# Two batches of one-hots per instruction, a destination copy over 16 rows, and 56 expert tiles in a graph and expert network

### What does this kernel compute?

```python
def conv(x, src, dst, W_l, b_l, W_r):
    summed = segment_sum(x[src], dst, num_segments=6250)
    deg = segment_sum(ones_like(dst), dst, num_segments=6250)
    return (summed / maximum(deg, 1)[:, None]) @ W_l + b_l + x @ W_r

def reference(x, src, dst, ...):          # x (6250, 256) float32; src, dst (206250,) int32
    n = layernorm(x)
    h = relu(conv(n, src, dst, W1_l, b1, W1_r))
    x = x + conv(h, src, dst, W2_l, b2, W2_r)
    n = layernorm(x)
    top_w, top_i = top_k(n @ Wg + bg, 2)
    w = sum(one_hot(top_i, 8) * softmax(top_w)[..., None], axis=1)
    for e in range(8):                    # W1 (8, 256, 1024), W2 (8, 1024, 256)
        out += w[:, e:e+1] * (gelu(n @ W1[e] + b1[e]) @ W2[e] + b2[e])
    return x + out
```

### What does the change do?

- The copy of every 128th destination has 1616 elements instead of 1613, written as 16 rows of 101.
- One pair of VectorE instructions makes the one-hots of two batches (8 blocks of 128 and of 98 columns instead of 4), the ring has eight slots instead of four, and VectorE waits for and releases two slots at a time. The buffer of the one-hots grows to hold them. The mean of a tile is placed behind batches 2 and 3 instead of behind batch 3, the rectifier behind 12 and 13 instead of behind 12.
- The number of expert tiles is (6272 * 2 + 8 * 255) // 256 = 56 instead of 49 + 8 = 57, and every engine's loop over them ends on an odd tile.

```diff
--- before.py
+++ after.py
@@ -46,12 +46,13 @@
 FW = 448
 KW = GRP * NT
 KSTEP = 4
-COARSE = -(-(N_EDGES + WINX) // P)
+COARSE = 16 * -(-(N_EDGES + WINX) // (16 * P))
 E_ROWS = COARSE + 8
 EPAD = E_ROWS * P
 ECH = -(-N_EDGES // P)
 DST_PAD = 8191
-RING = 4
+RING = 8
+WIDE = 2
 XSCALE = 1024.0
 EPS = 1e-5
 
@@ -60,7 +61,8 @@
 HC = H // P
 FT = 256
 CAPR = NPAD + FT
-NF = NPAD * 2 // FT + NE
+NF = (NPAD * 2 + NE * (FT - 1)) // FT
+assert NF % 2 == 0
 QT = 7
 NX = NT // QT
 EARLY = 3
@@ -173,7 +175,8 @@
         assert NQ * SUB * (2 * WIN + WINX) + SUB * FW <= 2 * 6656 and E_ROWS <= SUB * FW
         assert 5 * COARSE <= NQ * SUB * (2 * WIN + WINX) and FW <= COARSE
 
-        onehots = sb("onehots", [P, 2 * NQ * SUB * WIN], F16)
+        onehots = sb("onehots", [P, RING * SUB * (P + KW)], F16)
+        assert RING * SUB * (P + KW) >= 2 * NQ * SUB * WIN
         oh1 = part(onehots, 0, RING * SUB * P).rearrange("p (r s n) -> p r s n", r=RING, s=SUB)
         oh2 = part(onehots, RING * SUB * P, RING * SUB * KW).rearrange("p (r s n) -> p r s n", r=RING, s=SUB)
         key = [part(onehots, k * NQ * SUB * WIN, NQ * SUB * WIN, F16, GP).rearrange("p (q s w) -> p q s w", q=NQ, s=SUB)
@@ -403,8 +406,9 @@
         @block.sync
         def _(sp):
             with nc.allow_non_contiguous_dma(reason="every 128th destination"):
-                sp.dma_start(coarse_d.rearrange("(n a) -> n a", a=1),
-                             edges[0:COARSE * P * 2].rearrange("(n a) -> n a", a=2 * P)[:, 0:1]).then_inc(s_coarse_raw, 16)
+                sp.dma_start(coarse_d.rearrange("(q n a) -> q n a", q=16, a=1),
+                             edges[0:COARSE * P * 2].rearrange("(q n a) -> q n a", q=16, a=2 * P)[:, :, 0:1]
+                             ).then_inc(s_coarse_raw, 16)
 
             def load_pair(e, k):
 
@@ -589,10 +593,11 @@
                     sp.wait_ge(s_add[slot], added)
                     load_meta(f, slot)
             step(1, 1)
-            with sp.Fori(1, (NF - 1) // 2) as i:
+            with sp.Fori(1, NF // 2 - 1) as i:
                 step(2 * i, 0, 32 * i)
                 step(2 * i + 1, 1, 32 * i)
-            step(NF - 1, 0, 32 * ((NF - 1) // 2), load=False)
+            step(NF - 2, 0, 32 * (NF // 2 - 1))
+            step(NF - 1, 1, 32 * (NF // 2 - 1), load=False)
 
 
         @block.gpsimd
@@ -756,7 +761,6 @@
             with pool.Fori(1, NF // 2) as i:
                 add(2 * i, 0, 32 * i)
                 add(2 * i + 1, 1, 32 * i + 32)
-            add(NF - 1, 0, 32 * (NF // 2))
             for i in range(2):
                 pool.wait_ge(s_add[i], 32 * even(NF)[i])
 
@@ -936,11 +940,10 @@
                         xt_copy(f + 1, 1 - slot)
             xt_copy(0, 0)
             step(0, 0, first=True)
-            with act.Fori(0, (NF - 3) // 2) as i:
+            with act.Fori(0, NF // 2 - 1) as i:
                 step(2 * i + 1, 1)
                 step(2 * i + 2, 0)
-            step(NF - 2, 1)
-            step(NF - 1, 0, nxt=False)
+            step(NF - 1, 1, nxt=False)
 
 
         @block.tensor
@@ -1225,13 +1228,14 @@
             turn_rows(0, 0, 16, first=True)
             step(0, 0, 16, prev=False, first=True)
             step(1, 1, 32, second=True)
-            with pe.Fori(1, (NF - 1) // 2) as i:
+            with pe.Fori(1, NF // 2 - 1) as i:
                 step(2 * i, 0, 16 * i + 16)
                 step(2 * i + 1, 1, 16 * i + 32)
-            step(NF - 1, 0, nxt=False)
+            step(NF - 2, 0, 16 * (NF // 2))
+            step(NF - 1, 1, nxt=False)
             e = pe.snap(before, min_val=0, max_val=NE - 1)
             for c in range(HC - LAG, HC):
-                output(NF - 1, c, 0, e)
+                output(NF - 1, c, 1, e)
 
 
         @block.vector
@@ -1386,16 +1390,16 @@
 
             def onehots_of(u, slot, j, first=False):
                 if not first:
-                    dve.wait_ge(s_cnt, BPT * u + j - RING + 1)
+                    dve.wait_ge(s_cnt, BPT * u + j - RING + WIDE)
 
                 for k, (oh, ids, width) in enumerate(((oh1, iota, P), (oh2, iotak, KW))):
-                    half = [P, SUB, width // 2, 2]
+                    half = [P, WIDE * SUB, width // 2, 2]
                     last = dve.tensor_tensor(
-                        oh[:, j % RING, :, :].rearrange("p s (n a) -> p s n a", a=2),
+                        oh[:, j % RING:j % RING + WIDE, :, :].rearrange("p r s (n a) -> p (r s) n a", a=2),
                         ids[:, :].rearrange("p (s n a) -> p s n a", s=1, a=2).to_broadcast(half),
-                        keyt[slot][:, k, j * SUB:(j + 1) * SUB, :].rearrange("p s (n a) -> p s n a", n=1
-                                                                             ).to_broadcast(half), ALU.is_equal)
-                last.then_inc(s_oh, 1)
+                        keyt[slot][:, k, j * SUB:(j + WIDE) * SUB, :].rearrange("p s (n a) -> p s n a", n=1
+                                                                                ).to_broadcast(half), ALU.is_equal)
+                last.then_inc(s_oh, WIDE)
 
             def mean(p, slot, layer):
 
@@ -1421,12 +1425,12 @@
 
                 if build:
                     start_tile(t + 1, 1 - slot)
-                for j in range(BPT):
+                for j in range(0, BPT, WIDE):
                     if build:
                         onehots_of(t + 1, 1 - slot, j)
-                    if post and j == M_AT:
+                    if post and j == M_AT - M_AT % WIDE:
                         mean(t - 1, 1 - slot, 0)
-                    if post and j == H_AT:
+                    if post and j == H_AT - H_AT % WIDE:
                         relu(t - 1)
 
             def general(t, layer):
@@ -1453,13 +1457,13 @@
             base = ch.start + ch.n
             with dve.If(bad < 1):
                 start_tile(0, 0)
-                for j in range(BPT):
+                for j in range(0, BPT, WIDE):
                     onehots_of(0, 0, j, first=j < RING)
 
                 start_tile(1, 1)
-                for j in range(BPT):
+                for j in range(0, BPT, WIDE):
                     onehots_of(1, 1, j)
-                    if j == 1:
+                    if j == 0:
                         conv_scales()
                     if j in (4, 6, 8, 10):
                         conv_weights(j // 2 - 2)
@@ -1706,15 +1710,16 @@
             step(1, 1)
             step(2, 0)
             step(3, 1, stored=32)
-            with dve.Fori(2, (NF - 1) // 2) as i:
+            with dve.Fori(2, NF // 2 - 1) as i:
                 step(2 * i, 0, stored=32 * i - 32)
                 step(2 * i + 1, 1, stored=32 * i)
-            step(NF - 1, 0, nxt=False, stored=32 * ((NF - 1) // 2) - 32)
+            step(NF - 2, 0, stored=32 * (NF // 2 - 2))
+            step(NF - 1, 1, nxt=False, stored=32 * (NF // 2 - 1))
             ep = expert_of(NF - 1)
             for h in range(2):
-                y_bias(NF - 1, 0, h, ep, 32 * ((NF - 1) // 2))
+                y_bias(NF - 1, 1, h, ep, 32 * (NF // 2 - 1))
             for h in range(2):
-                y_weight(NF - 1, 0, h)
+                y_weight(NF - 1, 1, h)
 
 
 # ---- launch: one core; inputs and outputs as the reference has them, rows of zeros behind the
```

### What does the profiler show before the change?

The page is one execution under the profiler, slowest core; times in us unless marked ns, Lnnn a source line. Parts: engine busy times, 40 slices in busy tenths (PEclk is TensorE's granted clock), DMA queues, the critical chain, the costliest instruction groups (busy, mean ns, idle before and its releaser), DMA issues.

```text
span 2427.7 us, 65747 instructions
## 1 busy us (share of the span) xinstructions
PE 2091.7 (86%) x21273; PEld 1829.3 (75%) x21274; DVE 1652.8 (68%) x5046; ACT 1050.4 (43%) x1951; POOL 677.4 (28%) x539
## 2 busy tenths in 40 slices
PE   0006999987777999999999999999759999999997
PEld 0005888876666888888888888888648999999996
DVE  0698777789999877854444444444447778787776
ACT  0345666643333555533333333333324444444443
POOL 0350000048888100002223222323313232322223
PEclk9999999999998999999999999999979999999999
DMA  1732444435545222226454444454473332333232
GB/s 0 176 109 60 171 175 154 152 149 200 186 179 192 97 106 106 106 75 229 153 167 149 167 149 165 151 166 150 138 198 51 47 50 49 48 48 48 48 48 39
DMA packets 136794, 294.37 MB, mean 121 GB/s; under 512 B 48574, under 2 KB 108606, under 8 KB 123438
## 3 DMA queue, kind: packets, MB, share of 16 engines
q1 hardware_dynamic: 91422, 209.39, 26.8%
q0 software_dynamic: 36096, 78.00, 12.9%
q10 hardware_dynamic: 9232, 6.44, 0.9%
HBM read 164.57 MB, written 129.22 MB: 121 GB/s over the span
## 4 chain that ended last, share of the span: by engine, by line
PE 72%; DVE 14%; issue 5%; another core or an unknown queue 3%; DMA 2%; ACT 2%; SPq 0%; POOL 0%; DVEq 0%; ACTq 0%; POOLq 0%
PE bank L975 34%; PE bank L1186 12%; PE bank L1202 11%; DVE onehots L1393 6%; PE bank L1002 5%; PE bank L966 5%; PE bank L988 1%; PE bank L985 1%; PE bank L1173 1%; DMA arena<-split_d 1%; ACT arena L801 1%; DVE work L1280 1%; DVE sel L1555 1%; DVE work L1264 1%
## 5 line engine op out<-in xcount | busy, mean ns | idle before, releaser
L975 PE MATMUL bank<-arena 128*128 128x256 f16 x9604 | 1231.8, 275 | 0.0
L975 PEld LDWEIGHTS bank<-arena 128*128 128x128 f16 x9604 | 894.7, 98 | 95.9
L847 ACT ACTIVATE arena<-bank 128x392 f16<-128x392 f32 x784 | 382.5, 498 | 387.4 <-PE bank L966 380.0
L1393 DVE TENSOR_TENSOR onehots<-iota,keyt 128x512 f16<-128x512 f16 x784 | 381.7, 487 | 41.0 <-PE bank L966 24.3
L933 ACT ACTIVATE work<-bank,eb1T,cc 128x256 f32<-128x256 f32 x456 | 257.2, 564 | 336.2 <-PE bank L1186 335.4
L1186 PE MATMUL bank<-work,arena 128*128 128x256 f16 x2736 | 374.7, 274 | 1.1 <-DVE work L1658 1.1
L1202 PE MATMUL bank<-arena,work 128*128 x2736 | 372.7, 273 | 0.0
L966 PE MATMUL bank<-onehots 128*128 128x98 f16 x3136 | 278.2, 212 | 92.7 <-DVE onehots L1393 70.1
L1393 DVE TENSOR_TENSOR onehots<-iotak,keyt 128x392 f16<-128x392 f16 x784 | 331.2, 422 | 0.0
L966 PEld LDWEIGHTS bank<-onehots 128*128 128x128 f16 x3136 | 216.9, 101 | 147.7 <-DVE onehots L1393 70.1
L700 POOL DMA_INDIRECT xs_d<-onehots,posi x98 | 98.7, 1007 | 736.1 <-DVE msum L1579 721.2
(11 more groups left out here) (193 smaller groups left out, 1977.6 us busy)
## 6 DMA issues: line engine op xcount, KB each, us to landing
adj_d<-arena SPq DMA_DIRECT2D x47, 1568.0 KB, 6.0
arena<-adj_d SPq DMA_DIRECT2D x47, 1568.0 KB, 6.5
arena<-in_L_ffn_W SPq DMA_DIRECT2D x32, 512.0 KB, 6.0
work<-in_L_ffn_W POOLq DMA_DIRECT2D x32, 512.0 KB, 4.2
split_d<-work POOLq DMA_DIRECT2D x32, 512.0 KB, 2.9
work<-xs_d SPq DMA_DIRECT2D x57, 256.0 KB, 2.7
arena<-split_d POOLq DMA_DIRECT2D x5, 2048.0 KB, 10.9
arena<-in_x SPq DMA_DIRECT2D x7, 896.0 KB, 5.3
```

Of the source, the lines that this page charges most:

```text
L847: act.activation(view.rearrange("p a (s n) -> p a s n", n=GRP), cps[j % 2][:, 0:SUB * KW].rearrange("p (s a n) -> p a s n", s=SUB, n=GRP), ...
L975: last = pe.matmul(into[:, 0:D], adj[slot][:, a * P:(a + 1) * P], table[:, a, h * D:(h + 1) * D], start=(a == 0 and h == 0), stop=(a == NT ...
L1393: last = dve.tensor_tensor(oh[:, j % RING, :, :].rearrange("p s (n a) -> p s n a", a=2), ids[:, :].rearrange("p (s n a) -> p s n a", s=1, ...
```

### How long did it take before?

| | |
|---|---|
| time, median of 3 | 2436.64 us (2434.07 to 2438.84) |
| the profiled execution's own time | 2429.34 us |
| its span | 2427.7 us |
| mean granted TensorE clock | 0.977 of full speed |
| TensorE busy | 2091.7 us (86%) |
| VectorE busy | 1652.8 us (68%) |
| ScalarE busy | 1050.4 us (43%) |
| GpSimd busy | 677.4 us (28%) |
| adjacency blocks of layer one built and summed | about 198 to 1068 us of the span |
| layer two | about 1068 to 1755 us |
| expert tiles | about 1786 us to the end |

### What did the forecast say?

Three limits: the slow copy at the start, VectorE in layer one under GpSimd's weight split (TensorE behind it), TensorE in the experts. 67 + 15 + 11 = 93 us off 2436.6 gave 2344 us, range 2322 to 2368.

### Faster or slower?

The kernel now needs 4.5% less time.

The changed kernel took 2327.22 us (median of 4, 2326.73 to 2327.72), the kernel before beside it 2436.05 us: a ratio of 0.9549, 95% interval 0.9534 to 0.9565, so 109 us less. The profiled executions differ by a little less, spans of 2427.7 and 2325.7 us, because the profiled execution of before was itself 7 us under its median.

What follows compares the result with a forecast made beforehand.

Steps and rivals of the forecast that it cites:

- 67 us at the start: Start: spreading the copy of every 128th destination over 16 engines moves everything behind up by 62 to 70 us, 67 taken.
- 15 us in layer one under GpSimd's weight split: Layer one, 523 to 800 us: fewer, longer one-hot instructions and eight slots give back 15 of 63 us of TensorE idleness.
- 11 us for an expert tile: Experts: one tile of TensorE work goes, 2384.82 minus 2373.89, 10.9 us.
- A landing in 4 to 6 us: Start: the copy's elements, about 45 ns each on one or two engines, should take 4 to 6 us over 16.
- The strongest way to end slower: Copy stays on one engine and double-length one-hots lose more to GpSimd collisions than they save: about 2454 us; slower 0.02.
- That VectorE limits this stretch: Layer one, 523 to 800 us, during GpSimd's weight split: VectorE busy 261.2 of 277 us, TensorE only 213.7.
- one-hots are worth next to nothing elsewhere: Layer one from 800 us on: TensorE busy 266.9 of 268 us, one-hots off the path, the change worth nothing.
- The fear that longer one-hots lose more to GpSimd than they save: Layer one under the split, part of the slower case: the 277 us stretch would grow by a tenth, 28 us; slower 0.02.
- The ring: Layer one under the split: eight slots bridge longer stalls, counted within the 15 us given back.

### Why the prediction held in the whole, and which term was too small

**The forecast.** It said 2344 us with a range of 2322 to 2368, as a sum of 67 us at the start, 15 us in layer one under GpSimd's weight split and 11 us for an expert tile. The kernel took 2327.22 us, 109 us less than before. The range held it. The term for layer one was mis-sized, by more than any other: 15 us forecast, 38 us in the trace.

**The main cause: the copy of every 128th destination.** More than half of the gain is there. It was argued that 1613 single elements go through one or two DMA engines because 1613 is prime, and that nothing can begin until they are through. Alone, the kernel before with 1616 elements in place of 1613, still in one dimension, took 2370.13 us against 2437.62: 67 us, the number forecast. A landing in 4 to 6 us was expected. The elements were that fast, since 1604 packets of under 512 bytes had moved by 4 us of the span, but the landing took 11.0 us in the changed kernel (12.1 us with the flat 1616):

```profile
coarse_d<-in_edges SPq DMA_DIRECT2D x1, 6.3 KB, 11.0
```

That line is from the DMA issues of the changed kernel's first 16 us, with the microseconds to landing last. The loads of x run beside it on the same queue; what held the landing until then no run shows. The 67 us came out although the landing was 5 us later than forecast, so part of that agreement is luck. In the profiled pair the start moved by 75.76 - 14.89 = 60.9 us; that the timed difference is 67 fits the slow copy's own spread, 73 to 81 us in six traces. More than the copy's own result hung on it: issuing the loads of x behind it took 62.21 us before and 1.52 us afterwards, so that x too came 60 us late. The strongest way to end slower was that the copy stays on one engine since its strides in DRAM are the same. It is excluded: the strides did stay the same, and the count decided.

The Trainium skill, "DMA: Bandwidth & Descriptors", section "Why a DMA increments its semaphore by 16 and not by 1", says that a DMA is spread over the largest number of engines, at most 16, that divides the slowest dimension of both access patterns. By that rule 1613 gives one engine and 1616 gives 16, written flat or as rows. The flat run agrees: the result went on at 13.18 us instead of 73 to 81. Whether the slow copy used one engine the trace does not settle, as the DMA share of 0.12 is the busy time of about two of 16.

**Layer one under the weight split: forecast 15 us, measured 38 us in the trace.** That VectorE limits this stretch was right, and so was that one-hots are worth next to nothing elsewhere: 35.5 of the 38 us lie there, 2.6 us in the first four tiles. The step that failed is the size. It gave back 15 of the 63 us in which TensorE was idle, without working out what a saving in VectorE's time a tile is worth while GpSimd takes a fixed amount of VectorE's time away. The one-hots of before by form (busy us, mean ns), first from 225 to 504 us, ahead of the split, then from 504 to 802 us, under it:

```profile
L1393 DVE TENSOR_TENSOR onehots<-iota,keyt 128x512 f16<-128x512 f16 x271 | 114.1, 421 | 19.1 <-PE bank L966 9.6
L1393 DVE TENSOR_TENSOR onehots<-iotak,keyt 128x392 f16<-128x392 f16 x272 | 96.8, 356 | 0.0
```

```profile
L1393 DVE TENSOR_TENSOR onehots<-iota,keyt 128x512 f16<-128x512 f16 x208 | 139.6, 671 | 4.0 <-PE bank L966 1.6
L1393 DVE TENSOR_TENSOR onehots<-iotak,keyt 128x392 f16<-128x392 f16 x208 | 126.3, 607 | 0.0
```

and of the changed kernel, from 163 to 442 us and from 442 to 750 us:

```profile
L1397 DVE TENSOR_TENSOR onehots<-iota,keyt 128x1024 f16<-128x1024 f16 x135 | 92.3, 684 | 2.2
L1397 DVE TENSOR_TENSOR onehots<-iotak,keyt 128x784 f16<-128x784 f16 x135 | 75.3, 558 | 0.0
```

```profile
L1397 DVE TENSOR_TENSOR onehots<-iotak,keyt 128x784 f16<-128x784 f16 x128 | 121.9, 952 | 0.0
L1397 DVE TENSOR_TENSOR onehots<-iota,keyt 128x1024 f16<-128x1024 f16 x128 | 120.8, 944 | 2.3
```

These means are mixtures, and they invite the reading that each instruction pays 250 to 330 ns to GpSimd, so that half as many pay half. The durations under the split (minimum/median/maximum in ns), first before, then in the changed kernel, show something else:

```profile
L1393 DVE TENSOR_TENSOR onehots<-iota,keyt x208: 409/415/2351, 505.2 to 801.5; 128x512 f16<-128x512 f16 x104
```

```profile
L1397 DVE TENSOR_TENSOR onehots<-iota,keyt x128: 675/684/2614, 442.5 to 749.2; 128x1024 f16<-128x1024 f16 x128
```

The medians are those of the quiet stretch: most one-hots are not touched, and a few are stretched by 1.0 to 1.5 us on average. The table counts, in the tiles under the split, the VectorE instructions that last over 0.1 us longer than the median of the same instruction in tiles 5 to 16. GpSimd runs 96 arithmetic instructions there in every one of these kernels. The last column is the time of these tiles less VectorE's quiet time for them.

| kernel | one-hot instructions | VectorE instructions stretched | tiles | us a tile | rest |
|---|---|---|---|---|---|
| before | 416 | 96 | 13 | 22.9 | 134 us |
| only eight slots | 448 | 80 | 14 | 22.7 | 148 us |
| only pairs, four slots | 240 | 95 | 15 | 20.7 | 139 us |
| pairs and eight slots | 272 | 80 | 17 | 18.8 | 131 us |
| changed kernel | 256 | 87 | 16 | 19.3 | 131 us |

About one VectorE instruction is stretched for each GpSimd instruction, whether VectorE issues 416 one-hots or 240. So the pairs did not halve the stretch: with four slots they left 95 of 96. What they cut is VectorE's own time. Its busy time in 12 quiet tiles (third of the counted columns, behind PE and PEld), before and after:

```profile
272.10:467.80 195.70, 189.17 (x2188) 166.10 (x2186) 150.36 (x457) 128.82 (x264) 0.00 (x0) 1.00 0.46 163
```

```profile
208.70:404.40 195.70, 189.15 (x2187) 166.16 (x2185) 133.03 (x266) 128.84 (x264) 0.00 (x0) 1.00 0.46 163
```

That is 12.5 us a tile before and 11.1 us after. The sums of the mean durations, 2 x (421 + 356) = 1554 ns for two batches against 684 + 558 = 1242 ns, overstate the saving, because each instruction starts about 80 ns before the one ahead of it has ended; by their starts, two batches took 1.22 us before and 1.08 us after.

The rest, what VectorE loses to GpSimd and to waits, goes with the split and not with the tile: 134 us before and 131 us after. What is left held 13 tiles of 12.5 us before and 16 of 11.1 us after. Three tiles more under the split need not be done behind it, where a tile takes 15.6 us: 47 us less, and the 16 tiles took 11 us longer than the 13 had, which leaves the 36 us. As an estimate from these numbers, the shorter VectorE time alone, with the loss left at 134 us, would have fitted 14.7 tiles into the same 297 us, worth 26 us. The remaining 10 us are not separated. TensorE's granted clock also rose, from 0.91 to 0.95, and its busy time a tile fell from 17.8 to 16.7 us; no run shows what that was worth by itself.

That GpSimd's arithmetic is the cause is shown by taking it away: with 8 of 1024 columns split, the kernel before took 2336.33 us against 2425.50, the one-hots 417 and 352 ns, and the tiles 15.6 us although the DMA share rose to 0.93. The fear that longer one-hots lose more to GpSimd than they save did not come true: 67 one-hots were stretched in the changed kernel, 78 before. The Trainium skill, "SBUF — State Buffer", section "Who interferes with whom", says that a VectorE instruction with two inputs in SBUF contends with a GpSimd instruction that reads SBUF, since its second input comes through the shared read interface, and that the shared ports are an exclusive lock. The trace agrees in kind: VectorE's one-hots, which have two such inputs, last up to 2351 ns beside GpSimd's instructions of 2133 and 2861 ns (medians), and about one is stretched for each of them.

**The ring.** It was said that eight slots bridge longer stalls. Alone they were worth nothing: 0.9993 (0.9979 to 1.0007) of the time before. VectorE, busy 94% of the stretch, had hardly a free moment to run ahead in, and what it lost less to GpSimd it waited longer for TensorE's product with the layer's weights, 40.4 us instead of 11.1. Pairs alone, with four slots, gave 16 us, and VectorE then waited 19.7 us under the split for free slots. Both together gave 30 us (interval 15 to 37), and 42 us of layer one in that kernel's trace, which is of the fastest of its four executions.

**The expert tile: forecast 10.9 us.** Alone it took 11 us off by the medians (4 to 12 by the interval of the ratio). The tiles' part of the trace shrank by 10.7 us. Not forecast was that 4.5 us come back behind them: from the last turn of rows to the end it takes 36.2 us instead of 31.7, all of it behind GpSimd's last instruction. The kernel with only the tiles changed shows the same, 11.1 us behind the start of that instruction instead of about 6.5. In the code, GpSimd's last addition now stands inside its loop and not behind it; whether that is the cause was not tried. Another 3.2 us went between layer one and the first expert tile, which the change leaves alone: that stretch took anything from 733.6 to 737.8 us in the eight traces.

The medians of the parts alone sum to 67 + 30 + 11 = 108 us, their ratios (0.9721, 0.9892, 0.9967) to about 102, and the whole is 109.

### What carries over to other kernels?

A transfer of many tiny elements is limited by how many DMA engines share it: look at the DMA share of a stretch where only one DMA is under way, and at the factors of the count, before its access pattern; three more elements were worth 67 us here. Where one engine's instructions are stretched by another engine, look at medians and counts and not only at means. Here about one VectorE instruction was stretched for each GpSimd instruction, however many VectorE issued, so merging VectorE's instructions saved their own fixed time and not the stretch. A small saving a tile was still worth more than its size, because the loss stayed the same for the whole stretch while more tiles went through it. The larger prize was GpSimd's arithmetic itself, 89 us. A deeper buffer pays only when its producer has time to fill it, so make the producer cheaper first and test both together.

### What did the runs show of the hardware?

- A copy of 1613 four-byte elements held up all but the making of constants for 73 to 81 us at a DMA share of 0.12; 1616 elements landed in 11 to 12 us, with 1604 small packets moved by 4 us in the changed kernel.
- Issuing the two loads of x behind the slow copy on the same queue took 62.21 us, and nothing larger than 512 bytes had moved by 60 us; behind the fast copy it took 1.52 us.
- The slow copy, the same in six kernels, ended anywhere between 73 and 81 us: at 73 to 74 us in three traces and at 79 to 81 in the three of the other chip.
- While GpSimd ran 96 tensor instructions, 80 to 96 VectorE instructions were stretched in each of five kernels, one-hots among them by 0.8 to 1.6 us on average; the others kept their duration, and none of the one-hots was stretched while DMAs moved 340 GB/s.
- VectorE's one-hots start about 80 ns before the one ahead has ended, so durations must not be summed: 1554 ns by durations was 1.22 us by starts.
- GpSimd pays as well: the median of its scaling of 1024 columns rose from 2861 to 3202 ns beside the longer one-hots, and the whole split from 293 to 305 us.
